# Self and shared attention in one block, their last and first steps taken in turn

### What is the reference?

```python
x = _layernorm(x + _L0_attn_ref(x, ...))             # phase attention
x = _layernorm(x + _L0_xattn_ref(x, ctx, ctx, ...))  # "cross"
x = _layernorm(x + _L0_ffn_ref(x, ...))              # fake-quantised FFN
x = _layernorm(x + _L1_attn_ref(x, W_qkv, b_qkv))    # "self"
x = _layernorm(x + _L1_xattn_ref(x, ctx, Wq, Wkv, Wo))  # "shared": one k and one v for all heads
x = _layernorm(x + _L1_ffn_ref(x, ...))              # ternary FFN

# self: qkv = x @ W_qkv + b; softmax(q k^T) v per head, no output projection
# shared: q = x @ Wq; k, v = split(ctx @ Wkv); softmax(q k^T * 16**-0.5) v @ Wo
```

### What does the change do?

`attention` becomes a description of a stage whose five engine programs are generators: each `yield` is the border of a step. A new function, `attentions`, takes a list of steps of one or more stages and runs every engine through that list. Self and shared now share one block, one ring of banks and the tiles `probs`, `heads_t` and `z`; where shared takes such a tile over it waits for self's last use. Shared's set-up and weight loads stand behind self's step 1. From self's step 13 on, a step of self and a step of shared (from -6) are taken in turn, so self 13 is followed by shared -6 and self 19 by shared 0. To make room in SBUF, shared has two buffers for the turned x in place of five, and the heads are multiplied in place (no `heads_n`). All semaphores of both stages are cleared at the one end.

```diff
+def attentions(nc, order, x_all, consts, inputs, turned_dram, x_peaks=None):
+    ring = bank_order(order)
...
+        tiles = {name: ... for name, shape in shapes.items()}     # probs, heads_t, z
+        for kind, (ctx_dram, weights) in inputs.items():
+            last = attention(nc, kind, stack, sems, ring, stages, banks, tiles, ..., last)
+            stages[kind] = last
+        stack.callback(clear, nc, sems)
+        block = stack.enter_context(nc.Block())
+        @block.sync
+        def _(sp):
+            programs = {kind: stage.sync(sp) for kind, stage in stages.items()}
+            for kind, _ in order:
+                next(programs[kind], None)
...
-            for n in range(FIRST, LAST + 1):
+        for n in range(FIRST_STEP, LAST_STEP + 1):
+            yield
...
-                wait(sp, made["v" if own else "q"], u - 4)
-                sp.dma_start(x_t[:, u % 5, :, :], ...)
+            wait(sp, made["q"], u - 1)
+            sp.dma_start(x_t[:, u % XS, :, :], ...)               # XS = 2 in shared
...
-                wait(sp, heads_ready, u - 1)
+            wait(sp, made["out"], u - 1)
...
-                    nc.gpsimd.tensor_tensor(heads_n[:, u % 2, :, :], heads_d[:, u % 2, :, :], recip_d[:, u % 2, :, :], ALU.mult)
+                nc.gpsimd.tensor_tensor(heads_d[:, u % 2, :, :], heads_d[:, u % 2, :, :], recip_d[:, u % 2, :, :], ALU.mult)
...
+                if earlier is not None and n == 0:
+                    act.wait_ge(earlier.made[f"V{half}"], B)       # probs
...
+            if earlier is not None and u < 2:
+                act.wait_ge(earlier.made["back1"], B)              # heads_t
...
+            if earlier is not None:
+                dve.wait_ge(earlier.normed, NT * (u + 1))          # x of batch u, in turn_x
...
+            if earlier is not None and u < 2:
+                dve.wait_ge(earlier.normed, NT * B)                # z
...
-        attention(nc, "self", x_all, consts, None, L1_attn, None)
-        attention(nc, "shared", x_all, consts, None, L1_xattn, turned_dram)
+        own, shared = steps("self"), steps("shared")
+        at = own.index(("self", 12)) + 1
+        late = [step for pair in itertools.zip_longest(own[at:], shared[1:]) for step in pair if step is not None]
+        attentions(nc, own[:9] + shared[:1] + own[9:at] + late, x_all, consts, {"self": (None, L1_attn), "shared": (None, L1_xattn)}, turned_dram)
```

More of the change, by code:

```diff
@@ L1 @@
+import itertools
 from contextlib import ExitStack
@@ L100, in plain_head, with bank_order @@
     return 4 * (i // 4) + (i + 2) % 4
-def bank_order(kind, first, last):
+def bank_order(order):
     ring = Ring(8)
-    for n in range(first, last + 1):
-        for quarter in range(4):
+    for kind, n in order:
+        for quarter in range(4 if n is not None else 0):
             for k in (2 * quarter, 2 * quarter + 1):
@@ L118, in bank_order, with steps, __init__, wait_taken @@
     return ring
-def attention(nc, kind, x_all, consts, ctx_dram, weights, turned_dram, x_peaks=None):
+FIRST_STEP, LAST_STEP = -6, B + 3
+def steps(kind):
+    return [(kind, None)] + [(kind, n) for n in range(FIRST_STEP, LAST_STEP + 1)]
+class Stage:
+    def __init__(self, exp_done, max_taken, made, moved, normed):
+        self.exp_done, self.max_taken, self.made, self.moved, self.normed = exp_done, max_taken, made, moved, normed
+    def wait_taken(self, pe, name, number):
+        if name == "scores":
+            pe.wait_ge(self.exp_done, number + 1)
+        elif name == "plain":
+            pe.wait_ge(self.max_taken, number + 1)
+        else:
+            pe.wait_ge(self.moved[name], number + 1)
@@ new lines, in attentions, with _ @@
+def attentions(nc, order, x_all, consts, inputs, turned_dram, x_peaks=None):
+    ring = bank_order(order)
+    with ExitStack() as stack:
+        sems = []
+        banks = [stack.enter_context(nc.psum_tensor(f"{order[0][0]}_bank{i}", [P, 2 * S], F32)) for i in range(ring.size)]
+        shapes = {"probs": [P, 2, H // 2, 2 * S], "heads_t": [P, 2, QUADS, S], "z": [P, 2, NT, D]}
+        tiles = {name: stack.enter_context(nc.sbuf_tensor(f"{order[0][0]}_{name}", shape, F32)) for name, shape in shapes.items()}
+        stages, last = {}, None
+        for kind, (ctx_dram, weights) in inputs.items():
+            last = attention(nc, kind, stack, sems, ring, stages, banks, tiles, x_all, consts, ctx_dram, weights, turned_dram, x_peaks, last)
+            stages[kind] = last
[6 more added lines that the diff above has]
+                next(programs[kind], None)
+        @block.tensor
+        def _(pe):
+            programs = {kind: stage.tensor(pe) for kind, stage in stages.items()}
+            for kind, _ in order:
+                next(programs[kind], None)
+        @block.scalar
+        def _(act):
+            programs = {kind: stage.scalar(act) for kind, stage in stages.items()}
+            for kind, _ in order:
+                next(programs[kind], None)
+        @block.gpsimd
+        def _(pool):
+            programs = {kind: stage.gpsimd(pool) for kind, stage in stages.items()}
+            for kind, _ in order:
+                next(programs[kind], None)
+        @block.vector
+        def _(dve):
+            programs = {kind: stage.vector(dve) for kind, stage in stages.items()}
+            for kind, _ in order:
+                next(programs[kind], None)
@@ L127, in attention @@
+def attention(nc, kind, stack, sems, ring, stages, banks, tiles, x_all, consts, ctx_dram, weights, turned_dram, x_peaks, earlier):
     ident = consts["ident"]
@@ new lines, in sb, with sem, dram @@
+    def sb(name, shape, dt=F32):
+        return stack.enter_context(nc.sbuf_tensor(f"{kind}_{name}", shape, dt))
+    def sem(name):
+        sems.append(stack.enter_context(nc.semaphore(f"{kind}_{name}")))
+        return sems[-1]
+    def dram(name, shape):
+        return nc.dram_tensor(f"{kind}_{name}", shape, F32, kind="Internal").ap()
+    probs, heads_t, z = tiles["probs"], tiles["heads_t"], tiles["z"]
+    rows = sb("rows", [P, 4, 1 if shared else 2, QUADS, S])
+    q_rows = rows[:, :, 0, :, :]
@@ new lines, in attention @@
+    if shared:
+        k_rows = sb("k_rows", [P, 4, 1, S])
+    else:
+        k_rows = rows[:, :, 1, :, :]
+    v_ones = sb("v_ones", [P, 4 if shared else 3, NT, 1 if shared else H, 32])
+    neg_max = sb("neg_max", [P, 2, H, NT])
+    max_blocks = sb("max_blocks", [P, 2, 32])
+    max_dram = dram("max", [B, H, S])
+    stats = sb("stats", [P, NT, 6])
+    mean_var = sb("mean_var", [P, 2, NT, 2])
+    var_eps = sb("var_eps", [P, NT])
+    rstd = sb("rstd", [P, NT])
+    if cross:
+        c_stage = sb("c_stage", [P, 6, NT, D])
+        b_out = sb("b_out", [P, D])
+        x_bias = sb("x_bias", [P, NT, D])
+        xc_t = sb("xc_t", [P, 2, 2, DT, S])
+        rows_dram = turned_dram
+    else:
+        XS = 2 if shared else 5
+        x_t = sb("x_t", [P, XS, DT, S])
+        if shared:
+            blocks = sb("blocks", [P, 2, 8, 32, NT])
+            blocks_dram = dram("x_turned", [B, D, S])
+        rows_dram = dram("rows_turned", [B, D if shared else 2 * D, S])
@@ new lines, in attention @@
+    if own:
+        qk_t = sb("qk_t", [P, 2, 2 * DT, S])
+        by_head = nc.dram_tensor("by_head", [B, H, S, DH], F32, kind="Internal").ap()
+        regrouped = sb("regrouped", [P, 3, NT, D])
+        b_qk = sb("b_qk", [P, 2 * DT])
+        b_v = sb("b_v", [P, D])
+        row_sum = sb("row_sum", [P, NT, H])
+        heads = sb("heads", [P, NT, D])
+    else:
+        heads_dram = dram("heads", [B, QUADS, P, S])
+        recip_dram = dram("recip", [B, H, S])
+        sums = sb("sums", [P, 2, 32])
+        recips = sb("recips", [P, 2, 32])
+        heads_d = sb("heads_d", [P, 2, DT, S])
+        recip_d = sb("recip_d", [P, 2, DT, S])
@@ new lines, in attention @@
+    if shared:
+        q_t = sb("q_t", [P, 2, DT, S])
+        c_t = sb("c_t", [P, 2, DT, S])
+        w_k4 = sb("w_k4", [P, DT, P])
+        ones_row = sb("ones_row", [P, 1])
+    w_sb = {name: sb("w_" + name, [P, DT, w.shape[1]]) for name, w in weights.items() if name.startswith("w")}
+    LOADS = len(weights) + (2 * DT - 1 if own else 0) + (8 if shared else 0)
+    weights_in, set_up, ones_ready = sem("weights_in"), sem("set_up"), sem("ones_ready")
+    c_in = sem("c_in")
+    turned, blocks_saved = sem("turned"), sem("blocks_saved")
@@ new lines, in attention @@
+    x_in, rows_saved, rows_in = sem("x_in"), sem("rows_saved"), sem("rows_in")
+    max_turned = sem("max_turned")
+    max_saved, max_in = sem("max_saved"), sem("max_in")
+    scattered, gathered = sem("scattered"), sem("gathered")
+    plain_ready, max_taken = sem("plain_ready"), sem("max_taken")
+    scores_ready, exp_done = sem("scores_ready"), sem("exp_done")
+    names = [name for quarter in PIECES[kind] for name, _ in quarter]
+    made = {name: sem("made_" + name) for name in names}
+    moved = {name: sem("moved_" + name) for name in names}
```

(221 more changed lines are left out.)

749 lines of the change are left out of this document (226 added, 523 removed).

### What did one profiled run look like?

One profiled execution on the slowest core, in us unless ns is written; L12 is line 12 of the kernel. 1 busy time (PEld: TensorE's weight loads), 2 busy tenths in 40 slices (PEclk: granted clock), 3 DMA queues, 4 the chain that ended last, 5 costly groups with the idle time before them and its releaser, 6 DMA issues. The chain is left out here.

```text
span 1960.3 us, 38950 instructions
## 1 busy us (share of the span) xinstructions
PE 1627.7 (83%) x15019; PEld 1084.2 (55%) x15028; DVE 1223.6 (62%) x2269; ACT 1026.2 (52%) x1570; POOL 465.6 (24%) x508
## 2 busy tenths in 40 slices
PE   5999938999975999997959999993999999326665
PEld 4777726666553444446846666652667776214443
DVE  7865415778732459765536676751656765158997
ACT  4878712766551459562215666660256666125655
POOL 1254440034443000001210111121002222324443
PEclk9999965999996999998979999996689999657888
DMA  3232226566520000000034444423345542210000
GB/s 114 89 95 80 83 58 131 134 156 154 121 89 13 0 1 1 0 1 0 1 69 85 81 84 87 91 41 78 94 117 135 139 134 80 80 46 17 21 21 28
DMA packets 235629, 139.65 MB, mean 71 GB/s; under 512 B 113984, under 2 KB 234560, under 8 KB 235456
## 3 DMA queue, kind: packets, MB, share of 16 engines
q1 hardware_dynamic: 235456, 137.26, 28.2%
HBM read 76.92 MB, written 60.29 MB: 70 GB/s over the span
## 5 line engine op out<-in xcount | busy, mean ns | idle before, releaser
L642 DVE TENSOR_REDUCE self_neg_max<-self_bank 128x2 f32<-128x512 f32 x256 | 158.8, 683 | 110.5 <-PE self_bank L429 110.4
L642 DVE TENSOR_REDUCE shared_neg_max<-shared_bank 128x2 f32<-128x512 f32 x256 | 160.0, 680 | 98.1 <-PE shared_bank L429 98.1
L642 DVE TENSOR_REDUCE cross_neg_max<-cross_bank 128x2 f32<-128x512 f32 x256 | 160.1, 682 | 75.7 <-PE cross_bank L429 75.2
L1283 PE MATMUL ffn_banks<-ffn_x_turned,up_turned 128*128 128x512 f32 x384 | 166.2, 593 | 0.0
L511 ACT ACTIVATE cross_probs<-cross_bank 128x512 f32<-128x512 f32 x256 | 134.1, 599 | 51.3 <-PE cross_bank L421 51.0
L511 ACT ACTIVATE self_probs<-self_bank 128x512 f32<-128x512 f32 x256 | 135.0, 599 | 48.1 <-PE self_bank L421 47.1
L511 ACT ACTIVATE shared_probs<-shared_bank 128x512 f32<-128x512 f32 x256 | 133.4, 601 | 49.9 <-PE shared_bank L421 49.7
L429 PE MATMUL cross_bank<-cross_rows 16*128 16x256 f32 x1024 | 143.1, 445 | 6.5 <-DMA cross_rows<-turned 6.5
L421 PE MATMUL cross_bank<-cross_rows 17*128 17x256 f32 x1024 | 134.2, 408 | 10.6 <-ACT cross_probs L511 5.3
L429 PE MATMUL shared_bank<-shared_k_rows,shared_rows 16*128 16x256 f32 x1024 | 135.8, 419 | 3.2 <-DMA shared_rows<-shared_rows_turned 2.1
L429 PE MATMUL self_bank<-self_rows 16*128 16x256 f32 x1024 | 132.9, 404 | 4.5 <-DMA self_rows<-self_rows_turned 4.4
(11 more groups left out here) (238 smaller groups left out, 3533.9 us busy)
## 6 DMA issues: line engine op xcount, KB each, us to landing
phase_heads<-phase_heads_t SPq DMA_DIRECT2D x16, 512.0 KB, 2.8
turned<-cross_xc_t SPq DMA_DIRECT2D x16, 512.0 KB, 5.6
cross_rows<-turned SPq DMA_DIRECT2D x64, 128.0 KB, 3.9
cross_heads<-cross_heads_t SPq DMA_DIRECT2D x16, 512.0 KB, 4.3
self_rows_turned<-self_qk_t SPq DMA_DIRECT2D x16, 512.0 KB, 3.0
self_rows<-self_rows_turned SPq DMA_DIRECT2D x64, 128.0 KB, 4.1
shared_heads<-shared_heads_t SPq DMA_DIRECT2D x16, 512.0 KB, 2.9
x_all<-in__x_dram SPq DMA_DIRECT2D x16, 256.0 KB, 3.7
```

The lines of the kernel that those rows point to most:

```text
L642: nc.vector.tensor_reduce(neg_max[:, u % 2, plain_head(i), :], bank("plain", u * H + i)[:, :].rearrange("p (t s) -> p t s", t=NT), AXX, AL ...
L1283: mm = nc.tensor.matmul(pair_of(job)[:, i % 2, :], w[:, dt, m * P:m * P + P], x_turned[:, dt, c * CHUNK:c * CHUNK + CHUNK], start=(dt == 0 ...
```

### What were the times without the change?

| What | Value |
|---|---|
| Median of 3 runs | 1969.47 us |
| The profiled execution | 1962.06 us, span 1960.3 us |
| PE busy over the span | 1627.7 us (83%) |
| DVE busy | 1223.6 us (62%) |
| ACT busy | 1026.2 us (52%) |
| POOL busy | 465.6 us (24%) |
| PE busy from 1200 to 1290 us (self running) | 88.94 of 90 us, granted clock 0.98 |
| PE busy from 1337 to 1361 us (self to shared) | 1.69 of 24 us, granted clock 0.50 |

### What was predicted before the run?

At the border of self and shared nothing is full: one chain of drain and fill bounds it, then SyncE's in-order queue. The terms -28 + 4 + 1 - 2 gave about -25 us: 1944 us, range 1933 to 1956.

### Did it help?

Change in run time: -1.0%.

The changed kernel takes 1945.89 us, the median of 18 runs (1935.49 to 1955.89), against 1966.7 us for the kernel before in the same session (18 runs, 1949.01 to 1974.26): 20.8 us less, a ratio of 0.9899 with an interval of 0.988 to 0.9919.

The account below looks back on a forecast made before the run.

Parts of the forecast that it names:

- What holds the border now: Border of self and shared: after the change SyncE's in-order queue holds the write of q behind self's last regroup.
- The forecast of 28.1 us for this step: Write of shared's first q: put some 0.4 us behind self's last regroup, it leaves 28.1 us earlier.
- The danger that was named beside it: Self's last three batches: one queue with two programs holds them back some 10 us each, 1975 us; chance of slower 0.04.
- The step that missed: shared's weights: Weight loads behind self's step 1: some 5 us in a queue free from 1068.66 to 1072.98, costing under 1 us.
- Clearing: End of the joined stages: 3.8 us for one stage's semaphores; clearing a second set there costs about 4 us.
- The clock in the fill: Shared's fill, at granted clock 0.50: a shorter standstill may give back 0 to 5 us, entered as 2.
- The forecast had -25 for this: Sum over border, clearing, weights and clock: -28 + 4 + 1 - 2, about -25 us.

### Why the time fell, and where the forecast of it missed

**The main cause.** The time fell by 20.8 us because the first steps of shared attention's fill now run beside self's last batches, and no longer stand behind self's drain, its barrier, its clearing and the loads of weights: the write of shared's first q left 28.5 us behind self's last regroup and now leaves 0.4 us behind it. With all else kept and the steps of self put ahead of those of shared again, inside the one block, the write left 15.8 us behind the regroup and the kernel took 1957.6 us, 6 us under the kernel before: 12.7 of the 28.1 us belong to the single block, 15.4 to the taking of turns. With the new code and smaller buffers in two blocks, self and shared together took 683.5 us against 683.9 in one trace each: the buffers are no part of it.

**What holds the border now** was said to be SyncE's in-order queue, in which the write of q stands behind the last regroup. It does: q was ready at 1338.46 and left at 1348.95, behind a regroup at 1348.54. That one waited for the scatter, issued from 1342.36 on. The Trainium skill, in "DMA: Bandwidth & Descriptors", section "Two DMAs through the same engine are not ordered", says that the issuing engine has to wait on the first transfer's semaphore before it issues the one that depends on it; the trace agrees, with 4.1 us from the end of the scatter's issue (1344.40) to the regroup. Whatever stands behind in that queue waits along, here the write of q. With the turns begun one step earlier, the write left 0.41 us behind the regroup of batch 14, and shared's first maxima came 12.3 us earlier against self's last regroup. The forecast of 28.1 us for this step was exact. The danger that was named beside it, that one queue with two programs holds back self's last batches, did not come: from self's maxima of batch 4 to its last regroup took 240.8 us after 243.0. It begins to show with the turns one step earlier: there that stretch took 244.8 us, and the first half of self's last scatter was ready at 1339.51 but left at 1342.41, behind a read for shared.

**The step that missed: shared's weights.** The forecast put them at under 1 us, because loads of some 5 us met a queue that was free for 4.3 us at that place. The loads held the queue for 6.6 us (1076.33 to 1082.90), but that was not what cost the time. The forecast looked at the queue and not at who waits for what the queue brings. TensorE's program has its wait for the weights behind self's step 1, at once; the last of them landed 3.53 us after TensorE was out of work. Behind that its clock was granted at 0.50 for 5.9 us and 0.75 for 6 more, so from the write of self's row maxima of batch 0 to that of batch 4 took 73.5 us where it had taken 65.8: 7.7 us for a wait of 3.5. With that wait alone moved to shared's first step, and the loads left where they are, it took 65.7 us at full clock, though the loads still made the queue late. The 7.7 us are not a fixed price: with self's steps put ahead of shared's, and with the turns begun one step earlier, waits of 3.71 and 3.82 us at the same place cost 5.2 and 5.4 us, as the clock in the 8 us behind them was 0.79 and not 0.50. The Trainium skill, "TensorE: Matmul & The Clock Gate", Part 1, "What's actually happening", says that the throttled clock is the default and that activity releases it; the trace agrees, at 0.50 behind the standstill and 1.00 from 1096 us on.

**Clearing.** The forecast was 4 us for a second set of semaphores at the end; the stretch from the last norm to the next stage's first load went from 3.8 to 6.9 us, so 3.1. It is 6.9 us in all four kernels with one block and 3.6 us with the new code in two. No row shows the clearing itself; that it takes this time is read from the edit. It is not new work: self's semaphores were cleared at the border before.

**The clock in the fill** was to give back 2 us, a size that no row had shown. It gave nothing: the fill still ran at 0.50, and from the write of q to shared's first maxima it took 22.0 us where it had taken 20.1.

**Not foreseen.** Near shared's end, from the write of its row maxima of batch 12 to that of batch 15 took 56.0 us in place of 51.3, with the clock granted at 0.66 from 1619 to 1639 us, where the kernel before had 0.83 and 1.00 at the same place. TensorE was busy for 9.28 of the first 10 us in both. It took 56.0 in all three kernels that begin the turns at self's step 13 or put the stages in sequence in one block, and 51.3 when the turns began a step earlier. What sets it off wasn't isolated.

**The sum.** Self and shared together, from self's first maxima to the ternary stage, fell by 14.1 us in the traces (683.9 to 669.8): -28.1 at the border, +7.7 at the weights, +3.1 for the clearing, +1.9 in the fill, +4.7 near shared's end, and about -3.4 in smaller differences. The forecast had -25 for this. Measured were 20.8 us, with an interval from 16 to 24, so the forecast of the time came closer than its terms deserve, and that is luck. The two traced executions themselves differ by 14.7 us, nearly all of it in these two stages. The other 6 us lie between the traces and the medians: the kernel before was traced 4.6 us below its median, the changed kernel 1.5 us above its own. No trace places them. Stages whose work is the same differ by more than that from one execution to the next: cross took 233.0 and 240.7 us in two traces of the kernel before, and the ternary stage was 8.3 us shorter in the trace after the change.

### What carries over to other kernels?

When two stages are joined, follow the in-order queue across the border, transfer by transfer: the first transfer of the new stage goes when the last wait of the old one ahead of it is done, and its place in the list was worth as much here as the barrier, the clearing and the loads that were taken out ahead of it (15.4 and 12.7 us). When loads are moved into a running stage, ask for each engine where its wait for them stands, not only whether the queue has room; put the wait at the first use. A standstill of TensorE cost more than its length here, since the clock behind it was lower: 5.2 to 7.7 us for waits of 3.5 to 3.8.

### What did the runs show of the hardware?

- A kernel with nothing changed falls into different patterns of the granted clock: cross attention took 233.0 us at 0.93 and 240.7 us at 0.90 in two traces of the kernel before. The ternary stage took 241.5 to 251.0 us over all the kernels, though its code is the same, while self and shared repeated within 0.8 us in the four traces that keep them apart. A difference of 5 us in the whole time has to be looked for in the stretch that was changed.
- Nearly the same standstill of TensorE was followed by different clocks: behind waits of 3.53, 3.71 and 3.82 us at one place, the granted clock over the next 8 us was 0.50, 0.79 and 0.79, and the waits cost 7.7, 5.2 and 5.4 us.
- With the semaphores of one more stage to clear, the next stage's first load came 3.1 us later behind the last norm (6.9 against 3.8 us).
